# Attention scores on four 32-row tiles, with the projections cut into pieces and placed anew

## What was changed

- Scores: keys are no longer padded. A head's 32 rows of queries and keys form a matmul of their own; four heads, on the four row groups, write to four PSUM banks. ONE has one scores step per tile (48 matmuls of 128 columns), TWO has two (24 matmuls of 256 columns each). The maximum becomes a step apart (`max`).
- The query projection and the output projection are cut into four pieces each, placed between transposes and values products. The queries go to bank 2, and are split in one or two steps (`q_cast`).
- The values product and the router stream 96 columns in place of 32 and 8; what lies beyond their own columns is overwritten later or not read.
- The mask is written in one piece; the copy of statistics (`keep`) and the zeroing of padded keys go.

```diff
-    ONE: """new scores 2, next x_turn, new p_turn 1, new pv 0, new keep, old o_turn,
-            new scores 3, old o_proj, new exp 2, new p_turn 2, new pv 1, new exp 3, old h_norm,
-            next q_proj, next q_rest, next mask_rest, last clock 8, new p_turn 3, old h_turn, new pv 2, next scores 0, next exp 0,
-            old router, next scores 1, new sums, new pv 3, next exp 1, new o_norm, next p_turn 0, old rank, last clock 12""",
+    ONE: """new p_turn 0, old o_turn, new exp 2, new max 3, new p_turn 1, new exp 3, new pv 0, old o_proj 0,
+            new p_turn 2, old o_proj 1, new pv 1, new p_turn 3, old o_proj 2, next x_turn, old o_proj 3, old o_add,
+            next q_proj 0, next q_proj 1, next q_proj 2, next q_proj 3, old h_norm, new sums, next q_cast 0, next mask,
+            old h_turn, new pv 2, next scores 0, next max 0, next exp 0, new pv 3,
+            next max 1, next exp 1, old router, new o_norm, next max 2, old rank, last clock 12""",
...
+    TWO: """new p_turn 0, old o_turn, new exp 2, new max 3, new p_turn 1, new pv 0, new exp 3, new p_turn 2, old o_proj 0,
+            new pv 1, new p_turn 3, old o_proj 1, new scores 1, new max 4, new exp 4, new pv 2, new max 5, new exp 5,
+            old o_proj 2, new pv 3, old o_proj 3, new max 6, new exp 6, new max 7, new exp 7, new p_turn 4, old o_add,
+            new p_turn 5, new pv 4, next x_turn, new p_turn 6, new pv 5, next q_proj 0, next q_proj 1, new p_turn 7, old h_norm,
+            next q_proj 2, next q_proj 3, new sums, next q_cast 0, next q_cast 1, next mask, old h_turn, new pv 6,
+            next scores 0, next max 0, next exp 0, new pv 7, next max 1, next exp 1, old router, new o_norm, next max 2, old rank, last clock 12""",
...
-        q_bank = {ONE: bank[2], TWO: m_ps[:], WIDE: m_ps[:]}
-        r_bank = {ONE: bank[3], TWO: m_ps[:], WIDE: m_ps[:]}
+        q_bank = {ONE: bank[2], TWO: bank[2], WIDE: m_ps[:]}
...
-                            for i, j in PRODUCTS:
-                                ins = nc.tensor.matmul(bank[n % width.banks].rearrange("p (h k) -> p h k", h=width.hpg),
-                                                       q_part[i][:, h0 // 4 * P:(h0 // 4 + 1) * P],
-                                                       k_heads[j][:, h0:h0 + width.hpg, 0:width.keys],
-                                                       start=(i, j) == PRODUCTS[0], stop=(i, j) == PRODUCTS[-1])
+                            blocks = DC // width.sessions
+                            pe.wait_ge(q_ok, 4 * t + (n + 1) * blocks)
+                            for c in range(n * blocks, (n + 1) * blocks):
+                                at = width.score_at(4 * c)
+                                for i, j in PRODUCTS:
+                                    for row in range(4):
+                                        r = slice(row * DH, (row + 1) * DH)
+                                        ins = nc.tensor.matmul(bank[row][:, at:at + width.keys], q_part[i][r, c * P:(c + 1) * P],
+                                                               k_part[j][r, c, 0:width.keys],
+                                                               start=(i, j) == PRODUCTS[0], stop=(i, j) == PRODUCTS[-1])
...
-                            ins = nc.tensor.matmul(r_to[:, 0:E], h_t[:, c * P:(c + 1) * P], router_sb[:, c, :],
+                            ins = nc.tensor.matmul(m_ps[:, 0:SPAN], h_t[:, c * P:(c + 1) * P], router_sb[:, c * E:c * E + SPAN],
...
-                            ins = nc.tensor.matmul(o_ps[:, h * DH:(h + 1) * DH], p_sb[n % 2][:, k * P:(k + 1) * P],
-                                                   vals[width][:, tile_k * D + h * DH:tile_k * D + (h + 1) * DH],
+
+                            cols = min(SPAN, D - h * DH)
+                            ins = nc.tensor.matmul(o_ps[:, h * DH:h * DH + cols], p_sb[n % 2][:, k * P:(k + 1) * P],
+                                                   vals[width][:, tile_k * D + h * DH:tile_k * D + h * DH + cols],
```

More of the change, by code:

```diff
@@ L44 @@
 WIDE_KV = KTILES * P * DC
-KPAD = H * 2 * P
-KPAD_AT = WIDE_KV
-WT_AT = KPAD_AT + 2 * KPAD
+KEYS = DC * 2 * P
+KEYS_AT = WIDE_KV
+WT_AT = 2 * WIDE_KV
 BASE = 1
+SPAN = 3 * DH
 F32 = mybir.dt.float32
@@ L82, in __init__ @@
         self.chunks = self.groups * chunks_per_group
-        self.ahead = ahead
-        self.banks = ahead + ahead % 2
+        self.sessions = sessions
+        self.q_cut = q_cut
         self.slots = 4 if chunks_per_group == 1 else 1
-        self.scored = SCORED // self.groups
+        self.scored = SCORED // sessions
         self.turned = TURNED // self.chunks
@@ new lines, in session, with score_at @@
+    def session(self, group):
+        return group * self.hpg * self.sessions // H
+    def score_at(self, h):
+        return h // 4 % max(1, DC // self.sessions) * self.keys
+ONE, TWO, WIDE = Width(1, 4, 1, 1, DC), Width(2, 2, 1, 2, DC // 2), Width(KTILES, 1, 4, H, DC)
+STEPS = {
+    ONE: """new p_turn 0, old o_turn, new exp 2, new max 3, new p_turn 1, new exp 3, new pv 0, old o_proj 0,
[9 more added lines that the diff above has]
+            next scores 0, next max 0, next exp 0, new pv 7, next max 1, next exp 1, old router, new o_norm, next max 2, old rank, last clock 12""",
+    WIDE: "new x_turn, new q_proj 0, new q_proj 1, new q_proj 2, new q_proj 3, new q_cast 0, "
+          + ", ".join(f"new scores {g}, new max {g}, new exp {g}, " + ", ".join(f"new p_turn {WIDE.cpg * g + c}, new pv {WIDE.cpg * g + c}" for c in range(WIDE.cpg))
@@ L122 @@
                       for g in range(WIDE.groups))
-          + ", new sums, new o_norm, new o_turn, new o_proj, new h_norm, new h_turn, new router, new rank",
+          + ", new sums, new o_norm, new o_turn, new o_proj 0, new o_proj 1, new o_proj 2, new o_proj 3, new o_add, new h_norm, new h_turn, new router, new rank",
 }
-ENTRY = """next x_turn, next clock 6, old o_turn, next q_proj, next q_rest, old o_proj, next mask_rest,
-           old h_norm, next kv 0, old h_turn, old router, next kv 1, old rank, next clock 10,
-           next scores 0, next clock 6, next exp 0, next scores 1, next exp 1, next p_turn 0, next scores 2"""
@@ L129 @@
-OLD_ALONE = "old clock 4, old o_turn, old o_proj, old clock 12, old h_norm, old h_turn, old clock 3, old router, old clock 5, old rank, old clock 14, old rows_end"
+ENTRY = """next x_turn, next clock 5, old o_turn, next q_proj 0, next q_proj 1, next q_proj 2, next q_proj 3,
+           next q_cast 0, next q_cast 1, old o_proj 0, old o_proj 1, old o_proj 2, old o_proj 3, old o_add, next mask,
+           old h_norm, next kv 0, old h_turn, old router, next kv 1, old rank, next clock 6,
+           next scores 0, next clock 7, next max 0, next exp 0, next max 1, next exp 1, next max 2"""
@@ L132, in steps @@
+OLD_ALONE = "old clock 4, old o_turn, old o_proj 0, old o_proj 1, old o_proj 2, old o_proj 3, old clock 12, old o_add, old h_norm, old h_turn, old clock 3, old router, old clock 5, old rank, old clock 14, old rows_end"
 def steps(order, tiles):
@@ L140, in entry_order, with __init__ @@
 def entry_order(width):
-    left_out = [f"next kv {width.ktiles}", f"next scores {width.ahead}"]
+    left_out = [f"next kv {width.ktiles}", "next q_cast 1" if width.q_cut == DC else ""]
     return ",".join(entry for entry in ENTRY.split(",") if " ".join(entry.split()) not in left_out)
 class Chain:
-    def __init__(self, engine, sem, start, passed=None):
-        self.engine, self.sem, self.n, self.passed = engine, sem, start, passed
+    def __init__(self, engine, sem, start, passed=None, by=1):
+        self.engine, self.sem, self.n, self.passed, self.by = engine, sem, start, passed, by
     def __call__(self, ins):
-        ins.then_inc(self.sem, 1)
-        self.n = self.n + 1
+        ins.then_inc(self.sem, self.by)
+        self.n = self.n + self.by
         wait_apart(self.engine, self.sem, self.n, self.passed)
@@ L218, in build @@
         ln2 = sb("ln2", [P, 12])
-        neg_max = sb("neg_max", [P, H + 8])
-        row_sum = sb("row_sum", [P, H + 8])
+        neg_max = sb("neg_max", [P, H])
+        row_sum = sb("row_sum", [P, H])
         seen = sb("seen", [P, H])
@@ L298, in build @@
         q_part = [q_r[:, (1 + i) * D:(2 + i) * D] for i in range(2)]
-        k_part = [big_r[:, KPAD_AT + i * KPAD:KPAD_AT + (i + 1) * KPAD] for i in range(2)]
-        k_pad = [part.rearrange("p (c j k) -> p c j k", c=DC, j=4) for part in k_part]
-        k_heads = [part.rearrange("p (h k) -> p h k", h=H) for part in k_part]
+        k_part = [big_r[:, KEYS_AT + i * KEYS:KEYS_AT + (i + 1) * KEYS].rearrange("p (c k) -> p c k", c=DC) for i in range(2)]
         part_w = [big_r[:, i * SHARED * WEXP:(i + 1) * SHARED * WEXP] for i in range(2)]
@@ L543, in _ @@
         def _(pool):
-            for s in (mask1_ok, xn_ok, e_parts):
+            for s in (mask_ok, xn_ok, e_parts):
                 pool.sem_inc(s, BASE)
@@ L598, in tile @@
```

(92 more changed lines are left out.)

60 lines of the change are left out of this document (18 added, 42 removed).

## The program it belongs to

```python
Q = (einsum('btd,od->bto', x_q, Wq) + bq).reshape(B, T, 16, 32)      # K, V from the context alike
scores = einsum('bhqd,bhkd->bhqk', Q, K) * scale
scores = where(attn_mask[:, None, :, :], -inf, scores)
A = softmax(scores, axis=-1)
out = einsum('bhqk,bhkd->bhqd', A, V) ; return einsum('btd,od->bto', out, Wo) + bo
...
x = x + attention(layernorm(x), ctx_1024, mask)
logits = xf @ router_w + router_b            # xf = layernorm(x)
topk_vals, topk_idx = top_k(logits, 2)
...
x = x + routed_out + shared_out
```

## Baseline

| | before |
|---|---|
| median of 3 executions | 854.63 us (849.05 to 855.35) |
| profiled execution, its own time | 851.08 us |
| its span | 849.3 us |
| busy PE / PEld / DVE / ACT / POOL | 773.2 / 606.0 / 516.8 / 243.7 / 275.4 us |
| mean granted TensorE clock | 0.972 of full speed |

### Its profile

How to read it: one execution, slowest core, us unless ns; L and a number is a source line. 1 busy time by engine, 2 the same in 40 slices (tenths; PEclk the granted TensorE clock), 3 DMA queues, 4 the chain that set the end, 5 groups by cost and what they waited for, 6 DMA issues and landing times.

```text
span 849.3 us, 15722 instructions
## 1 busy us (share of the span) xinstructions
PE 773.2 (91%) x4370; PEld 606.0 (71%) x4371; DVE 516.8 (61%) x1611; ACT 243.7 (29%) x758; POOL 275.4 (32%) x275
## 2 busy tenths in 40 slices
PE   0789999997899999999998889999999998999996
PEld 0558877774568888887874647777777776888885
DVE  6466677763466566676662684444444448677775
ACT  3034444442025434454341002222222231000000
POOL 5213333332312242233311591951800005232221
PEclk9898999998899999999999899999999999999999
DMA  9440111111050010103101613753423223223222
GB/s 331 141 163 27 39 38 38 63 39 53 7 176 27 15 37 26 39 14 105 57 25 57 243 44 100 253 173 107 164 99 99 99 74 87 74 87 98 74 86 86
DMA packets 39492, 75.74 MB, mean 89 GB/s; under 512 B 7632, under 2 KB 13776, under 8 KB 38928
## 3 DMA queue, kind: packets, MB, share of 16 engines
q1 hardware_dynamic: 26688, 40.27, 14.7%
q0 software_dynamic: 7568, 25.43, 9.1%
q10 hardware_dynamic: 5184, 9.44, 3.0%
HBM read 48.65 MB, written 26.48 MB: 88 GB/s over the span
## 4 chain that ended last, share of the span: by engine, by line
PE 75%; DVE 8%; ACT 6%; issue 6%; SPq 3%; DMA 2%; ACTq 0%; DVEq 0%; POOL 0%; POOLq 0%
PE s_ps L900 12%; PE s_ps L936 9%; PE m_ps L768 7%; PE o_ps L832 6%; PE s_ps L793 6%; PE p_ps L824 5%; PE o_ps L953 5%; ACT probs L1002 4%; PE m_ps L920 3%; PE s_ps L761 3%; PE p_ps L694 3%; PE m_ps L761 3%; PE o_ps L920 3%; PE m_ps L688 2%; PE p_ps L688 2%
## 5 line engine op out<-in xcount | busy, mean ns | idle before, releaser
L1002 ACT ACTIVATE probs<-probs,neg_max 128x128 f32<-128x128 f32 (+1 forms) x256 | 113.6, 447 | 62.5 <-DVE neg_max L1216 62.5
L900 PE MATMUL s_ps<-big_r,q_r 128*128 x432 | 103.2, 394 | 1.2 <-DVE q_r L1392 1.1
L832 PEld LDWEIGHTS o_ps<-bias_v,p_sb 128*128 128x128 f32 x768 | 94.8, 193 | 3.4 <-DVE o_h L1240 2.3
L1216 DVE CUSTOM_DVE_ANT_0 probs<-s_ps,bias_v 128x128 f32<-128x128 f32 (+1 forms) x256 | 78.0, 354 | 31.3 <-PE s_ps L793 22.1
L793 PE MATMUL s_ps<-big_r,q_r 128*128 128x512 f32 x288 | 95.4, 441 | 1.7 <-DVE bias_v L1171 1.1
L900 PEld LDWEIGHTS s_ps<-big_r,q_r 128*128 128x128 f32 x432 | 79.9, 188 | 23.2 <-issue 7.6
L832 PE MATMUL o_ps<-bias_v,p_sb 128*128 128x32 f32 x768 | 96.1, 269 | 0.0
L620 POOL DMA_INDIRECT expert_in<-h_sb,slot_u x32 | 32.9, 1028 | 178.9 <-DVE slot_u L1276 174.0
L936 PE MATMUL s_ps<-big_r,q_r 128*128 128x512 f32 x336 | 81.8, 400 | 2.6 <-DVE big_r L1321 1.9
L936 PEld LDWEIGHTS s_ps<-big_r,q_r 128*128 128x128 f32 x336 | 63.2, 191 | 16.6 <-DVE big_r L1321 2.7
L824 PE MATMUL p_ps<-ident,probs 128*128 128x128 f32 x384 | 61.5, 284 | 13.6 <-ACT probs L1002 11.9
(11 more groups left out here) (224 smaller groups left out, 1343.4 us busy)
## 6 DMA issues: line engine op xcount, KB each, us to landing
expert_out<-probs ACTq DMA_DIRECT2D x36, 256.0 KB, 2.0
big<-in_L_ffn_routed_w_dram SPq DMA_DIRECT2D x12, 512.0 KB, 7.5
big<-in_L_ffn_routed_w_dram POOLq DMA_DIRECT2D x12, 512.0 KB, 5.9
x_sb<-expert_in SPq DMA_DIRECT2D x19, 256.0 KB, 2.6
xn<-expert_in SPq DMA_DIRECT2D x19, 256.0 KB, 2.8
x_sb<-in_x_dram SPq DMA_DIRECT2D x17, 256.0 KB, 2.7
big<-in_mask_BxSxS_bk_dram SPq DMA_DIRECT2D x4, 1024.0 KB, 9.1
out_dram<-acc SPq DMA_DIRECT2D x16, 256.0 KB, 2.0
```

Of the source, the lines that this page charges most:

```text
L832: ins = nc.tensor.matmul(o_ps[:, h * DH:(h + 1) * DH], p_sb[n % 2][:, k * P:(k + 1) * P], vals[width][:, tile_k * D + h * DH:tile_k * D + ...
L900: ins = nc.tensor.matmul(bank[k], row_part[k][i][:, c * P:(c + 1) * P], big_r[:, ds(at[k] + (ring_at[j] + c * 2 * F), 2 * F)], start=c == ...
L1002: nc.scalar.activation(p, p, ACT.Exp, bias=neg_max[:, s:s + 1], scale=-1.0, accum_out=row_sum[:, s:s + 1]).then_inc(exp_ok, 1)
L1216: nc.vector.tensor_tensor_reduce(probs[:, width.at(h):width.at(h) + width.keys], src, bias, -SCALE, -2 * MASKED, ALU.add, ALU.min, neg_max ...
```

## A guess before measuring

TensorE was taken to bound the attention slices. Scores savings less added waiting gave +8 us in the first batch and -14 us in the second, with about -1 us in setup: 854.6 - 7 = 848 us, range 828 to 872.

## On the chip

New time over old: 1.059, so slower.

The kernel became slower: 906.43 us median (895.6 to 909.38) against 851.84 us before, a ratio of 1.059 with a 95% interval of 1.054 to 1.064. The ratio leaves out the run of 909.38 us, which counts as a slow one. The profiled execution took 905.42 us and its span is 903.4 us. TensorE is busy as long as before, 773.8 us against 773.2, though the scores now give it less to do, and the span is 54 us longer.

A forecast was written before the change was run, and what follows sets the result against it.

The forecast's parts named there:

- TensorE as the limit where the change acts: Attention slices: TensorE is busy over 90% of them and the chain of waits runs mostly through it.
- Each microsecond per tile as worth 8 per batch: Attention tiles: the same transpose returns every 26.75 us (second batch) and 19.5 us (first), so each microsecond counts 8 times.
- the whole setup: Setup: no padding of keys any more, about -1 us.
- The cost of the scores: Scores matmuls per tile: 3.9 us (first batch) and 7.9 us (second) become 3.2 us, saving 0.7 and 4.7 us.
- one behind the other, 6.0 us: Scores: 48 small matmuls running serially at 0.125 us each, the pace of a short values product.
- the strongest case for a slower kernel: Scores cost 6.0 us at either width, +2.1 and -1.9 us per tile; with waiting about 880 us; slower 0.30.
- The waiting given back: TensorE waits per tile, as all scores of a session come at once: 1.7 us more (first batch), 3.0 us (second).
- the wait for the split of the queries: Before the scores, TensorE waits for this split behind only a transpose and one values product; no separate size given.
- VectorE's maxima in front of the router's choice: First batch: at 0.21 us per head on VectorE, two groups hold the router's choice back by 1.7 us.
- the sum: Whole kernel: first batch +8 us, second -14 us, setup about -1 us, so 854.6 - 7 = 848 us.
- The 96 columns cost nothing: Wider streamed columns: free as long as the 0.125 us of a short values product is set by the weight load.

## Looking back

### Why the prediction was wrong

The forecast was 848 us, 828 to 872; measured were 906.43 us, 5.9% above the kernel before. The main cause is the new order of the steps: TensorE waits for serial chains on the other engines, and the granted clock falls behind the waits, from a mean of 0.972 to 0.915. With dummy matmuls in the waits alone the changed kernel took 873.7 us, so the clock is about 33 us of the 54. With the same instructions, but the router and the rank moved ahead, around the scores, the changed kernel took 868.7 us, and with dummies in what was left of the waits as well 851.2 us, even with before (ratio 0.999, 0.995 to 1.002). So the other 21 us or so are the lengths of the waits less what the scores gained; how they divide further was not measured.

Point by point:

- TensorE as the limit where the change acts: this held, 72% of the chain of waits still runs through it. Each microsecond per tile as worth 8 per batch: too large. The steady interval between two tiles grew by 6.1 us in the first batch and 2.7 us in the second, which by 8 would make 49 and 22 us; from the first tile to the eighth the batches took 39 and 15 us longer. Between the batches 58.1 us became 53.9, where 1 us less was forecast for the whole setup.
- The cost of the scores: the prediction took 0.33 us for one matmul of 512 columns, 28.6 us of busy time by 87, so 3.9 and 7.9 us per tile in the first and the second batch, and 3.2 us afterwards in both. It missed twice. The busy time counts the end of a step that runs into the next one: in the trace of the kernel before a step of three such matmuls, 0.94 to 0.96 us long, starts 0.78 to 0.80 us ahead of the next step where nothing is waited for, 0.26 us each, so the scores took about 3.2 and 6.4 us. Afterwards 48 matmuls took 1.56 us in a tile of the first batch (1.49 to the start of the next step) and twice 0.98 us in one of the second (0.92). The scores thus save 1.7 and 4.6 us, where 0.7 and 4.7 were forecast; the second came out right by luck, as two misses cancel. The bound "one behind the other, 6.0 us", which carried the strongest case for a slower kernel, did not come up: 5.58 us is what the same 48 matmuls took at the full clock when each was put on all 128 rows. The Trainium skill (TensorE: Matmul & The Clock Gate, Part 3: Packing small matmuls) says that small matmuls at different tile positions of the array run concurrently; the trace agrees, with 1.56 us against these 5.58 us.
- The waiting given back: 1.7 us more in a tile of the first batch and 3.0 in the second. This term was too small, above all for the first batch: the waits went from 1.3 to 5.1 us per tile there (3.8 more) and from 0.4 to 3.9 us in the second (3.5 more). In one traced tile of the first batch the 5.1 us are 0.55 for the normalized rows, 1.19 for the split of the queries, 1.60 for the choice of experts, 0.28 for probabilities and 1.44 for the slots. Of the mechanisms named, the wait for the split of the queries came true. VectorE's maxima in front of the router's choice did not: they end at 142.05 us of that trace and the router's matmuls at 142.02, so they hold the choice back by 0.03 us and not by 1.7. The 1.60 us are the length of the choice itself, five small dependent operations, with no step for TensorE between the router and the rank. The wait for the slots was not seen: the router shares a PSUM bank with the turn of the attention output, so this turn must wait until VectorE has read the rank out of it, and VectorE does that last.
- The step that failed outright is one that the sum did not have: it priced a microsecond of waiting as a microsecond. Over 142 to 146 us of the trace of the changed kernel TensorE worked 0.87 us of 4, and the clock was 0.59 and 0.56 of full in the next two windows of 2 us; a values step took 1.86 us where it takes 1.03 at the full clock. The clock line of the kernel before, with 8s among the 9s, showed already that it could fall. The Trainium skill (TensorE: Matmul & The Clock Gate, Part 1: The HAM clock gate) says that a block sets the clock by how busy the engine has been recently; the trace agrees, with the lower level behind 4 us in which TensorE worked 0.87 us.
- "The 96 columns cost nothing": as a cost nearly right, 0.86 us in place of 0.81 for a values step. But they were weighed only as a cost. With 32 and 8 columns again the changed kernel took 936.0 us at a clock of 0.866, so the wide columns were worth 30 us in this order.

A rival cause, that matmuls on 32 rows do not keep the clock up, fell in two runs: with dummies in the waits the clock was 0.968 and more with the same row tiles, and with every scores matmul on all 128 rows it was 0.905 over the run, and the kernel took 985.2 us. In the second batch, where these full-row scores leave the waits as they were, the clock was 0.91 against 0.90 with row tiles.

### What to carry to other kernels

Making one TensorE step short does not help if other engines' chains then stand bare: for each step, write down what it waits for and how much TensorE work the list has between the producer and it, and check also the waits that a shared bank brings. A short serial chain on VectorE belongs behind the longest block that TensorE can do without it; moving the router ahead of the scores brought 38 us with the same instructions. Where the clock line shows anything below full, price idle time of TensorE above its length: here filling it with useless matmuls gained 33 us. That repairs a loss and is no gain over the kernel before: in the best run, 851.2 us, the 1.7 and 4.6 us per tile that the scores save are still spent on waits and dummies.

The Trainium skill (TensorEngine Tiling (Array Packing), PSUM Bottleneck) warns that tiling speeds up TensorE but not what drains PSUM. This case agrees: behind 1.56 us of scores VectorE needs 1.7 us for the maxima of only half the heads.

### What the runs showed of the hardware

- 48 float32r matmuls of 32 rows and 128 columns, with their weight loads, ended in 1.56 us, 0.033 us each; 24 of 256 columns in 0.98 us, 0.041 us each. The same matmuls on all 128 rows took 5.58 and 3.13 us at the full clock. The prediction had taken 3.2 us for the 48.
- In one traced tile of the first batch the clock fell to its lower level behind waits none of which was longer than 1.6 us, and streaming 96 columns in place of 32, most of them for nothing, raised the granted clock of the run from 0.866 to 0.915.
- Streaming three times the columns in the values product stretched its pace only from 0.81 to 0.86 us per eight matmuls.
